# Edge placing in a graph network: transposed float32 one-hots made directly from a broadcast row of ids

### Which function is being tuned?

```python
h = relu(concat([x_norm[senders], x_norm[receivers], e_embed]) @ W1 + b1)   # senders = src, receivers = dst
msg = h @ W2 + b2
out = x + segment_mean(msg, senders)
```

### What was edited?

The ids of a chunk are copied by one DMA to all 128 partitions (`dst_row`, 128 x 1024 int32). `target` holds, for each chunk, its least id plus the partition's number. VectorE compares the two and writes `hot_t` (float32, nodes on partitions) at once; the transposes of one-hots on TensorE and their copy on ScalarE are gone. The b table is float32, one part, and the b products are 8 float32 matmuls in place of 24 bfloat16 ones. `edge_in` no longer splits its rows.

```diff
-        attr, b_win, index = pair(o.tmp, "attr", [P, CH * D]), pair(o.tmp, "b_win", [W, PARTS * D], BF16), ...
-        hot, hot_t, rows = pair(o.tmp, "hot", [P, CH, W], BF16), pair(o.tmp, "hot_t", [W, CH, P], BF16), ...
+        attr, b_win, index = pair(o.tmp, "attr", [P, CH * D]), pair(o.tmp, "b_win", [W, D]), ...
+        dst_row, hot_t, rows = pair(o.tmp, "dst_row", [W, CE], I32), pair(o.tmp, "hot_t", [W, CH, P]), ...
...
@@ sync, load
                 sp.dma_start(b_win[h][:], k.b_table[bass.ds(least, W), :]).then_inc(b_landed[h], 16)
+                if n >= 2:
+                    sp.wait_ge(product, c - 1)
+                sp.dma_start(dst_row[h][:], dst[0:FULL * CE].rearrange("(c e) -> c e", e=CE)[bass.ds(c, 1), :].to_broadcast([W, CE])).then_inc(dst_landed[h], 16)
...
@@ tensor
             def add_b(h, b):
                 for t in range(CH):
-                    for i in range(PARTS):
-                        mm = pe.matmul(rows_ps[h][:, t, :], hot_t[h][:, t, :], b[:, i * D:(i + 1) * D], start=False,
-                                       stop=(t == CH - 1 and i == PARTS - 1), skip_group_check=True)
+                    mm = pe.matmul(rows_ps[h][:, t, :], hot_t[h][:, t, :], b[:], start=False, stop=(t == CH - 1), skip_group_check=True)

             def turn(c, h, used, n):
                 wait_alone(pe, loaded[h], 16 * (used + 1))
-                wait_alone(pe, hot_ready, c + 1)
                 if n >= 2:
-                    wait_alone(pe, hot_t_ready, c - 1)
+                    wait_alone(pe, attr_ready, c - 1)
                 for j in range(CH // 2):
-                    pe.transpose(attr_ps[h][:, j, :], attr[h][:, j * P:(j + 1) * P], k.ident[:])
-                turn_hot(h, hot[h]).then_inc(turned, 1)
+                    mm = pe.transpose(attr_ps[h][:, j, :], attr[h][:, j * P:(j + 1) * P], k.ident[:])
+                mm.then_inc(turned, 1)
...
@@ scalar, turned_back
                 act.copy(attr_t[h][:], attr_ps[h][:]).then_inc(attr_ready, 1)
-                act.copy(hot_t[h][:], hot_ps[h][:]).then_inc(hot_t_ready, 1)
...
@@ vector
-            link(dve, dve.tensor_copy(iota[:, 0:W], k.iota[:]), iota_set, 1)
+            link(dve, dve.tensor_tensor(target[:, 0:NCH], k.least[:], k.part_no[:].to_broadcast([P, NCH]), ALU.add), target_set, 1)
...
-            def make_hot(to, offset):
-                return dve.tensor_tensor(to[:], wide(iota[:, 0:W], 1, shape), wide(offset[:], 2, shape), ALU.is_equal)
+            def make_hot(h, node):
+                return dve.tensor_tensor(hot_t[h][:], dst_row[h][:].rearrange("w (p t) -> w t p", t=CH), wide(node, 2, [W, CH, P]), ALU.is_equal)
...
             def ahead(c, h, used, n):
                 if n >= 2:
-                    dve.wait_ge(turned, c - 1)
-                link(dve, dve.tensor_scalar(rel[h][:], k.dst_rel[:, bass.ds(c, 1), :]..., k.least_rel[:, bass.ds(c, 1)], None, ALU.subtract), rel_ready, c + 1)
-                make_hot(hot[h], rel[h]).then_inc(hot_ready, 1)
+                    dve.wait_ge(product, c - 1)
+                dve.wait_ge(dst_landed[h], 16 * (used + 1))
+                make_hot(h, target[:, bass.ds(c, 1)]).then_inc(hot_t_ready, 1)
```

More of the change, by code:

```diff
@@ L203, in constants @@
     k.iota = sb("iota", [P, W])
+    k.part_no = sb("part_no", [P, 1])
     k.window_neg = sb("window_neg", [P, WINDOWS])
@@ L214, in constants @@
     k.dst_rel = sb("dst_rel", [P, NCH, CH])
-    k.least_rel = sb("least_rel", [P, NCH])
+    k.least = sb("least", [P, NCH])
     k.win_row = sb("win_row", [1, 4 * NCH], I32)
@@ L227, in constants @@
     k.h_table, k.g_table = dram("h_table", [ROWS, PARTS * D], BF16), dram("g_table", [ROWS, PARTS * D], BF16)
-    k.b_table = dram("b_table", [ROWS + W, PARTS * D], BF16)
+    k.b_table = dram("b_table", [ROWS + W, D])
     k.sorted = dram("sorted_edges", [NCH * CE, D1])
-    k.windows = dram("windows", [5, NCH], I32)
+    k.windows = dram("windows", [4, NCH], I32)
     k.units = dram("units", [2, UNIT_COLS * P], I32)
@@ L241, in setup @@
         ids_f = [k.acc[0:HALF].rearrange("q w d -> q (w d)")[:, i * 2 * CE:(i + 1) * 2 * CE].rearrange("q (a e) -> q a e", a=2) for i in range(2)]
-        zeros, w_rows = o.tmp("zeros", [P, PARTS * D], BF16), o.tmp("w_rows", [D, 4, D])
-        least, most, first, last_w, count, span, rel = (o.tmp(s, [HALF, 2], I32) for s in ("least", "most", "first", "last_w", "count", "span", "rel"))
+        zeros, w_rows = o.tmp("zeros", [P, D]), o.tmp("w_rows", [D, 4, D])
+        least, most, first, last_w, count, span = (o.tmp(s, [HALF, 2], I32) for s in ("least", "most", "first", "last_w", "count", "span"))
         first_f, least_f, most_f = (o.tmp(s, [HALF, 2]) for s in ("first_f", "least_f", "most_f"))
-        rel_i = o.tmp("rel_i", [P, NCH], I32)
+        least_i = o.tmp("least_i", [P, NCH], I32)
         w_ps = o.psum("w_ps", [D, 8, D])
@@ L252, in setup @@
             "cleared", "ids_cleared", "x_cleared", "masks", "w_landed", "dst_float", "src_float", "relative", "ids_turned", "ids_kept")
-        windows_made, windows_stored, rel_landed, row_landed, zeros_stored, w_turned, step = o.sems(
-            "windows_made", "windows_stored", "rel_landed", "row_landed", "zeros_stored", "w_turned", "step")
+        windows_made, windows_stored, least_landed, row_landed, zeros_stored, w_turned, step = o.sems(
+            "windows_made", "windows_stored", "least_landed", "row_landed", "zeros_stored", "w_turned", "step")
         own.callback(o.clear)
@@ L281, in _ @@
             sp.wait_ge(windows_made, 1)
-            for i, w in enumerate((first, count, least, span, rel)):
+            for i, w in enumerate((first, count, least, span)):
                 sp.dma_start(k.windows[i].rearrange("(q a) -> q a", a=2), w[:]).then_inc(windows_stored, 16)
-            sp.wait_ge(windows_stored, 16 * 5)
-            sp.dma_start(k.win_row[:], k.windows[0:4, :].rearrange("(o i) c -> o (i c)", o=1)).then_inc(row_landed, 16)
-            sp.dma_start(rel_i[:], k.windows[4:5, :].to_broadcast([P, NCH])).then_inc(rel_landed, 16)
+            sp.wait_ge(windows_stored, 16 * 4)
+            sp.dma_start(k.win_row[:], k.windows.rearrange("(o i) c -> o (i c)", o=1)).then_inc(row_landed, 16)
+            sp.dma_start(least_i[:], k.windows[2:3, :].to_broadcast([P, NCH])).then_inc(least_landed, 16)
             sp.wait_ge(row_landed, 16)
@@ L320, in _ @@
             pool.iota(k.iota[:], [[1, W]], base=0, channel_multiplier=0, allow_small_or_imprecise_dtypes=True)
+            pool.iota(k.part_no[:], [[1, 1]], base=0, channel_multiplier=1, allow_small_or_imprecise_dtypes=True)
             pool.iota(k.window_neg[:], [[-W, WINDOWS]], base=0, channel_multiplier=0, allow_small_or_imprecise_dtypes=True)
@@ L387, in _ @@
             dve.tensor_scalar(count[:], count[:], 1, None, ALU.add)
-            dve.tensor_scalar(span[:], span[:], 1, None, ALU.add)
-            dve.tensor_tensor(rel[:], least_f[:], first_f[:], ALU.subtract).then_inc(windows_made, 1)
+            dve.tensor_scalar(span[:], span[:], 1, None, ALU.add).then_inc(windows_made, 1)
             for a in range(2):
@@ L407, in _, with project @@
             norm_vector(dve, k, norm, part_ready, keep_weights)
-            dve.wait_ge(rel_landed, 16)
-            dve.tensor_copy(k.least_rel[:], rel_i[:])
-def project(nc, k, name, depth, weights, feed, relu, table, keep, steps=False, out=None):
+            dve.wait_ge(least_landed, 16)
+            dve.tensor_copy(k.least[:], least_i[:])
+def project(nc, k, name, depth, weights, feed, relu, table, keep, steps=False, out=None, parts=1):
     with ExitStack() as own:
@@ L419, in project @@
         stage, h_t = pair(o.tmp, "stage", [P, GW, depth]), pair(o.tmp, "h_t", [depth, GW, P])
-        rows = pair(o.tmp, "rows", [P, GW, D]) if table is None else pair(o.tmp, "rows", [P, GW, PARTS, D], BF16)
-        left = pair(o.tmp, "left", [P, GW, D]) if table is not None else (None, None)
+        split = parts > 1
+        rows = pair(o.tmp, "rows", [P, GW, parts, D], BF16) if split else pair(o.tmp, "rows", [P, GW, D])
+        left = pair(o.tmp, "left", [P, GW, D]) if split else (None, None)
         turn_ps, rows_ps = pair(o.psum, "turn_ps", [P, GW + 1, P]), pair(o.psum, "rows_ps", [P, GW + 1, P])
         staged, turned, h_t_ready, product, kept = o.sems("staged", "turned", "h_t_ready", "product", "kept")
-        first_ready, second_ready, rows_ready = o.sems("first_ready", "second_ready", "rows_ready") if table is not None else (None, None, None)
+        first_ready, second_ready = o.sems("first_ready", "second_ready") if split else (None, None)
+        rows_ready = o.sem("rows_ready") if table is not None else None
         step = o.sem("step") if steps else None
@@ L460, in take @@
                     return
+                if not split:
+                    dve.wait_ge(rows_ready, g + 1)
+                    keep(dve, rows_ps[h][:, 0:GW, D:cols], g, None, step).then_inc(kept, 1)
+                    return
```

(54 more changed lines are left out.)

1 line of the change is left out of this document (removed).

### What does the profiler show before the change?

How to read it: one execution, slowest core, us unless ns; L and a number is a source line. 1 busy time by engine, 2 the same in 40 slices (tenths; PEclk the granted TensorE clock), 3 DMA queues, 4 the chain that set the end, 5 groups by cost and what they waited for, 6 DMA issues and landing times. The chain is left out here.

```text
span 7323.8 us, 144911 instructions
## 1 busy us (share of the span) xinstructions
PE 3460.2 (47%) x45080; PEld 3232.9 (44%) x45081; DVE 3714.4 (51%) x7028; ACT 1324.5 (18%) x2515; POOL 5350.3 (73%) x5308
## 2 busy tenths in 40 slices
PE   4222222222224333333333335666666666658888
PEld 3222222222223333333333334666666666657777
DVE  4555555555556555555556654222122122239998
ACT  2000000000001000000000002222222222239997
POOL 0777777777774777777777773777777777778886
PEclk9555555555556666666656656555555555569999
DMA  2111111111112111111111112111111111123333
GB/s 56 38 38 38 37 38 38 38 37 38 38 38 51 37 37 37 37 37 37 37 37 37 37 37 56 56 56 56 56 56 56 55 56 57 55 68 106 107 106 86
DMA packets 315377, 369.10 MB, mean 50 GB/s; under 512 B 177112, under 2 KB 177370, under 8 KB 315142
## 3 DMA queue, kind: packets, MB, share of 16 engines
q0 software_dynamic: 150528, 206.62, 12.3%
q1 hardware_dynamic: 163510, 161.65, 8.2%
q10 hardware_dynamic: 1298, 0.30, 0.0%
HBM read 298.33 MB, written 69.89 MB: 50 GB/s over the span
## 5 line engine op out<-in xcount | busy, mean ns | idle before, releaser
L599 PE MATMUL agg_sums<-agg_rows,agg_one_hot 128*128 128x64 bf16 (+1 forms) x18816 | 1080.2, 242 | 2794.6 <-DMA agg_rows<-h_table,agg_index 1528.9
L599 PEld LDWEIGHTS agg_sums<-agg_rows,agg_one_hot 128*128 128x128 bf16 x18816 | 1024.2, 131 | 2854.5 <-issue 2188.9
L572 POOL DMA_INDIRECT agg_rows<-g_table,agg_index x1568 | 1592.2, 1015 | 570.6 <-issue 482.9
L572 POOL DMA_INDIRECT agg_rows<-h_table,agg_index x1568 | 1560.2, 995 | 589.2 <-issue 500.4
L961 POOL DMA_INDIRECT sorted_edges<-place_rows,place_index x1568 | 1522.6, 971 | 584.4 <-issue 468.1
L1095 DVE COPY place_rows<-src_f 128x8 f32 (+1 forms) x196 | 35.1, 179 | 1533.4 <-DMA sorted_edges<-place_rows,place_index 1532.5
L578 ACT CAST agg_index<-src_f 128x8 uint32 (+1 forms) x392 | 77.1, 197 | 4063.3 <-DVEq L684 4055.4
L669 DVE TENSOR_TENSOR acc<-acc,agg_sums 128x130 f32 x392 | 114.1, 291 | 1336.0 <-PE agg_sums L599 1324.5
L1001 PE MATMUL place_rows_ps<-edge_attr_w,place_attr_t 128*128 128x64 f32 x3136 | 705.4, 419 | 0.4 <-PE place_rows_ps L979 0.4
L1001 PEld LDWEIGHTS place_rows_ps<-edge_attr_w,place_attr_t 128*128 128x128 f32 x3136 | 688.8, 331 | 0.5 <-issue 0.5
L991 PE MATMUL place_attr_ps<-ident,place_attr 128*128 128x128 f32 x784 | 212.1, 425 | 722.1 <-DVE place_hot L1060 708.1
(11 more groups left out here) (170 smaller groups left out, 5642.9 us busy)
## 6 DMA issues: line engine op xcount, KB each, us to landing
by_src_edges<-sorted_edges SPq DMA_DIRECT2D x293, 260.0 KB, 2.6
place_attr<-in_edge_attr SPq DMA_DIRECT2D x195, 256.0 KB, 2.6
agg_rows<-h_table,agg_index POOLq DMA_INDIRECT x1568
agg_rows<-g_table,agg_index POOLq DMA_INDIRECT x1568
sorted_edges<-place_rows,place_index POOLq DMA_INDIRECT x1568
place_b_win<-b_table SPq DMA_DIRECT2D x196, 48.0 KB
h_table<-conv_in_rows SPq DMA_DIRECT2D x14, 336.0 KB, 2.7
g_table<-conv_in_rows SPq DMA_DIRECT2D x14, 336.0 KB, 2.7
```

Of the source, the lines that this page charges most:

```text
L572: pool.indirect_dma_start(rows[:, h, t, 0:PARTS * D], None, table, bass.IndirectOffsetOnAxis(ap=index[h][:, t:t + 1], axis=0)).then_inc(la ...
L599: mm = pe.matmul(to[:, 0:n], hot[:, t, :], rows[:, h, t, i * D:i * D + n], start=(i == 2 and t == 0), stop=(i == 1 and t == CH - 1), skip_ ...
```

### How long did it take before?

| | before |
|---|---|
| median of 3 runs | 7345.45 us (7303.0 to 7363.95) |
| the profiled execution | 7325.56 us, span 7323.8 us |
| busy share of the span: PE, PEld, DVE, ACT, POOL | 47%, 44%, 51%, 18%, 73% |
| mean granted clock of TensorE | 0.61 |
| DMA | 369.10 MB, mean 50 GB/s |

### What happened to the run time?

Change in run time: +0.27%.

| | before | after |
|---|---|---|
| median | 7345.29 us (7295.25 to 7374.51, 34 runs) | 7357.44 us (7333.33 to 7410.56, 34 runs) |
| mean of the same runs | 7342.3 us | 7362.2 us |
| the profiled execution | 7325.56 us, span 7323.8 us | 7366.3 us, span 7364.5 us |

The ratio is 1.0027 (95% interval 1.0014 to 1.0040): 10 to 29 us slower, where the runs of either kernel alone lie within some 80 us.

A forecast was written before the change was run, and what follows sets the result against it. The prediction took GpSimd's scatters alone to bound the placing, about 2001 us before and after, with other engines' work and the ids copy hidden. Only the projection's 15 us saving counted: 7345 - 15 = 7330 us, range 7280 to 7395.

The forecast's parts named there:

- a sum over the stages that the change touches: Whole kernel: 7345 us less 15 us in the b table's projection, placing unchanged, giving 7330 us.
- the stated range: Whole kernel: predicted time between 7280 and 7395 us, around 7330 us.
- GpSimd sets the pace of the placing: Placing: GpSimd's eight scatters per chunk, 8 x 1.276 = 10.2 us, alone bound the stage before and after.
- The 2001 us: Placing: stage length before and after, from 8 x 196 scatters at 1.276 us each.
- TensorE's sum of 8.3 us per chunk: Placing: TensorE's work per chunk goes from 7.3 to 8.3 us, still 2 us under GpSimd's 10.3.
- The feared way: Placing: TensorE at 1.2 GHz exceeds GpSimd; at 11 us a chunk, 7467 us; slower by over 1% given 0.11.
- VectorE's compare keeps its size: Placing: VectorE's compare stays the same size, with most of the chunk free on that engine.
- The copy of the ids to all partitions is hidden: Placing: 512 KB per chunk adds 51 GB/s, DMA share 0.19 to about 0.37; asked a chunk ahead, so hidden.
- The forecast's own rows: Placing: profile rows cited for GpSimd's waits, 232.6 us idle in 729 pieces with no releaser named.
- The saving of 15 us in edge_in: Projection writing the b table: no longer splitting it into three parts saves 15 us.
- VectorE's 74%: Stretch holding most of that projection: VectorE 74% busy, cited beside ScalarE's 35% for the 15 us saving.

### Why was the prediction wrong?

The forecast was 15 us faster by a sum over the stages that the change touches; measured are 12 us between the medians and 20 us between the means, slower. The time lies inside the stated range only because that range is far wider than either.

Two things went wrong. Most of the measured slowdown is TensorE's clock in projections, which the sum did not hold: with a burst of matmuls that keeps the clock up in both kernels, the difference of the means falls from 20 us to 0.1 us, about 6 either way. But the 15 us are not there with the clock up either, so the sum over the touched stages failed by itself: its one saving was 3.5 to 3.9 us and not 15, and the placing, put at no change, got 8 us longer.

- **GpSimd sets the pace of the placing: right.** The prediction said that GpSimd's eight scatters per chunk alone bound the stage, so that TensorE's, ScalarE's and VectorE's work could change for nothing. TensorE's busy time in 500 us of it rose from 322.6 to 393.0 us, ScalarE's fell from 106.2 to 56.1 us, and the stage took 2034.9 in place of 2030.6 us. Taking away the transposes and ScalarE's copies gained nothing, because they were never waited for. The 2001 us that it gave the stage leave out 13 longer stops of GpSimd; from the first scatter to the last it took 2019.7 us before. That would not matter to the difference if the stops stayed as long in the changed kernel, but they grew (see the copy of the ids below).
- **TensorE's sum of 8.3 us per chunk: right,** (355.2 + 349.1 + 105.5) / 97 = 8.35 us. The feared way, in which TensorE takes longer than GpSimd, did not come: between 5000 and 6000 us no scatter waited for more than 0.3 us on ScalarE's or VectorE's part of the rows.
- **VectorE's compare keeps its size: wrong, without cost.** It went from 1.22 to 2.04 us, now with int32 ids read at a stride of 8 elements and float32 written; which of these costs the time was not tried. GpSimd kept its pace with 97 of them in 1000 us.
- **The copy of the ids to all partitions is hidden: this step failed in part.** Some 106 GB/s and a DMA share of 0.36 came as worked out, and no wait for the ids shows. But the sum put the placing at no change. GpSimd stops once per 112 scatters, and that stop grew from 1.76 to about 2.4 us: the 13 stops cost 27.5 us in place of 18.9, and 26.6 to 26.9 us in four more traces with the copies. With the copy made for two chunks only they cost 22.5 us, so 5 us are the copy's and 3.6 us come from something else in the change. In the two traces with the clock held up the placing is 7.9 us longer, all of it in these stops. The forecast's own rows showed a longest wait of 1.8 us beside a usual one of 0.3, which it did not follow up. The Trainium skill says in "DMA: Bandwidth & Descriptors", section "SWDGE vs HWDGE vs iDMA", that GpSimd appends its descriptors to a ring which the DMA engines drain. A stop at a fixed count of scatters, longer with more traffic, would fit a ring to be drained first; no run here shows the ring, and the part that stays without the copies is not explained by it.
- **The saving of 15 us in edge_in, the projection that writes the b table and no longer splits it: this step failed, mis-sized.** It was put at 15 us from VectorE's 74% in a window that also held the norm. Measured are 3.9 us between the two plain traces and 3.5 us between those with the clock held up. TensorE's part fell only from 41.9 to 38.3 us: it was busy 39.3 us of it before and all of it after, so it bounds the projection, and VectorE's work was nearly all hidden behind it. At the low clock the saving is probably nothing: with the copy made for two chunks only, edge_in happened to run at 0.50 and took 68.4 us without the split, and conv2_in, as many matmuls of the same kind with the split, takes 68.4 us too. Edge_in with the split was not seen at the low level.
- **The clock of the projections: absent from the sum, and the main cause of the measured outcome.** The kernel has four projections, short TensorE stages between the long ones. In the traces each of them was seen at 2.4 GHz in one execution and at 1.2 GHz in another (some at both within one), and at the low level it takes 23 to 30 us longer. That moves a single time more than all the change does: of the 40.7 us between the two profiled spans, conv2_in gives 21.3 and edge_out 25.6, and what they execute did not change. With a burst of 48 matmuls before each projection, which held the clock up in both traces, the kernel before took 7297.19 us and the changed one 7299.13 us, means 7299.5 and 7299.6. The stages that the change touches then differ by +2.2 (setup), -3.5 (edge_in) and +7.9 us (placing), and the times tie within 6 us; of the 20 us between the means, some 13 to 20 show only while the clock is free.

What is left open is why the changed kernel lost more to the free clock over 34 runs. With only the last projection's clock free it did not (mean 7312.6 against 7318.1 us before, 10.9 either way). With only edge_in's free its mean was 14.8 us above before, 13.6 either way, with 8 against 4 of 12 times in the upper range; some 7 us of that are the touched stages themselves. Edge_in is the projection that the change touches, and the low level costs it 30 us after the change against an estimated 26.5 before (68.4 less the 41.9 that it took); it may be the seat, but this is not settled. Conv1_in and conv2_in alone were not tried, and conv2_in was at 0.50 in all three traces of the changed kernel that left its clock free (as it is, once more, and with two copies) and high in the only such trace of the kernel before. With the copy made for two chunks only the mean was 7335.1 us, 27 us under the earlier runs of the changed kernel, 19 either way, of which the placing accounts for 3 to 7 us; that is not explained either.

The Trainium skill, "TensorE: Matmul & The Clock Gate", Part 1, says that the same kernel varies from run to run because the point where the clock rises depends on a phase that is free of the kernel, and puts the cost of the slow start below 1% of a typical span. These traces agree that it varies; the size they do not: 23 to 30 us in each of four projections, which stay low for most or all of their length, is up to 1.4% of the kernel. The same page's section "Seeing it yourself" tells of a clock seen stuck for over 50 us, at a ratio still lower than here; conv2_in at 0.50 and 10.00 us busy in every 10 us, for 60 us, looks like such a case at half speed.

### What carries over to other kernels?

When one engine sets the pace of a stage, work moved between the others is free up to its period, and its price is what it does to that engine's own stops; look for the rare long interval as well as the usual one. Before a difference of 20 us in several milliseconds is put down to a change, cut both traces into stages and see whether the time sits in a stage that the change touches. A price per item that is multiplied by a count leaves out the rare stop, and a saving on one engine is worth only what the busiest engine of that stage lets through: read both engines' busy time inside the stage itself. Short TensorE stages can run at either clock: 48 small matmuls, some 5 us each time in a wait that exists anyway, were worth 45 us in the kernel before, more than the change itself. They did not always hold the clock: in four of six traces with bursts one projection behind a burst still had a mean of 0.66 to 0.81.

### What did the runs show of the hardware that was not expected?

- A projection can keep the low clock although TensorE is busy all the time: 10.00 us of 10.00 at 0.50, for 60 us (conv2_in in the changed kernel's first trace). Edge_in, the same kind of work after 44.8 us without a matmul, rose to 1.00 within 10 us in the same execution.
- The clock column is not to be trusted at the start of a trace. conv1_in shows 1.00 in every trace. In the changed kernel's first trace

```profile
100.00:110.00 10.00, 10.00 (x45) 8.35 (x44) 4.62 (x8) 3.88 (x7) 0.00 (x0) 1.00 0.20 57
110.00:120.00 10.00, 10.00 (x45) 8.35 (x44) 4.62 (x8) 3.96 (x7) 0.00 (x0) 1.00 0.25 70
```

and in its second

```profile
100.00:110.00 10.00, 8.57 (x69) 7.41 (x69) 7.35 (x13) 5.63 (x10) 0.00 (x0) 1.00 0.38 105
110.00:120.00 10.00, 9.06 (x73) 7.83 (x72) 7.62 (x15) 6.62 (x11) 0.00 (x0) 1.00 0.37 103
```

the counts per 10 us (45 and 69 to 73) and the length on TensorE (68.4 and 41.5 us) are those of the two levels in the other projections, and the column reads 1.00 for both. Count matmuls.

- The stop of GpSimd once per 112 scatters: 1.75 to 1.77 us in all 13 cases of the first trace of the kernel before, 1.78 to 2.87 us over the five traces of the changed kernel with all its copies.
- GpSimd's usual interval from one scatter's start to the next is 1.2734 to 1.2767 us on average, by execution; in kernels with and without the change it mostly lies near one or the other end. A difference of 2.7 ns over 1568 scatters is 4.2 us of a stage.
